# Causal attention with its diagonal cleared after the exponential on GpSimd, and state space inputs and step sizes in one program

## The diff under test

In `attend` the product that adds the triangle `below` to a diagonal tile of the shifted scores is gone. After the exponentials of a diagonal key tile, GpSimd sets their upper triangle to zero for four heads at once (128 x 512 f32), and `weigh` waits for that. In `state_space`, `scan_inputs` and `steps` become one program without loops. The B and C product of a chunk is issued after the input product of the next one; its bf16 parts are written straight into `bc`; buffers that exist twice are waited for one chunk later than before; the first polynomial step is a Square on ScalarE, and the polynomial lives in PSUM.

```diff
+        diagonal = lambda c, kt: c * TPC <= kt < (c + 1) * TPC
+        NDIAG = 2 * TPC
...
+                def clear(it, c, kt):
+                    pool.wait_ge(p_ready, it * NU + BASE[c] + (kt + 1) * G0 + 2)
+                    pool.sem_inc(pool_past, 1)
+                    lo = kt * P - c * CH
+                    block = probs[pv_of(c, kt) % 3][:, :, lo:lo + P]
+                    nc.gpsimd.affine_select(out=block, in_=block, compare_op=ALU.is_ge, fill=0.0, base=0,
+                                            pattern=[[0, G0], [1, P]], channel_multiplier=-1).then_inc(cleared, 1)
...
                 def body(it, side, follow):
+                    clear(it, 0, 0)
                     cut(it, 1)
                     if follow and later(it):
                         pool.wait_ge(pv_done, NPV * it)
                         pool.sem_inc(pool_past, 1)
                         fill(it + 1, 1 - side)
+                    for kt in range(1, TPC):
+                        clear(it, 0, kt)
                     if follow:
                         cut(it + 1, 0)
+                    for kt in range(TPC, TPB):
+                        clear(it, 1, kt)
...
-                    diag = q0 == kt * P
-                    last = nc.tensor.matmul(ps[:, bank, 0:n], k_rows[side][:, h, kt * P:(kt + 1) * P],
-                                            q_rows[side][:, c, h, q0 - c * CH:CH], start=True, stop=not diag)
-                    if diag:
-                        last = nc.tensor.matmul(ps[:, bank, 0:P], g["ident_bf"][:, :], below[:, :],
-                                                start=False, stop=True)
-                    last.then_inc(s2_ready, 1)
+                    nc.tensor.matmul(ps[:, bank, 0:n], k_rows[side][:, h, kt * P:(kt + 1) * P],
+                                     q_rows[side][:, c, h, q0 - c * CH:CH], start=True, stop=True).then_inc(s2_ready, 1)
                 def weigh(it, side, c, kt):
                     pe.wait_ge(p_ready, it * NU + BASE[c] + (kt + 1) * G0 + 2)
+                    if diagonal(c, kt):
+                        pe.wait_ge(cleared, NDIAG * it + kt + 1)
...
-        steps(nc, g, t)
         scan(nc, g, t)
...
+        fixing = lambda c: ps[:, BANK_F + 2 * (c % 2):BANK_F + 2 * (c % 2) + 2, :]
...
+                for c in range(NCH):
+                    side = c % 2
+                    pool.wait_ge(fix_step, NFIX * (c + 1))
+                    nc.gpsimd.tensor_tensor(log[side][:, :, :], log[side][:, :, :], fix[side][:, :, :],
+                                            ALU.add).then_inc(added, 1)
+                    pool.wait_ge(added, 2 * c + 1)
+                    pool.wait_ge(v_read, c + 1)
+                    nc.gpsimd.tensor_tensor(dt[:, :, at(c)], dt[:, :, at(c)], log[side][:, :, :], ALU.add).then_inc(added, 1)
...
+                def enter(c):
+                    if c:
+                        pe.wait_ge(x_copied, c)
+                        pe.wait_ge(z_copied, c)
+                    for k in range(4):
+                        last = nc.tensor.matmul(ps[:, BANK_X + k, :], L1A(w, "W_in")[:, k * P:(k + 1) * P], hT[:, at(c)],
+                                                start=True, stop=True)
+                    last.then_inc(xz_ready, 1)
+                def b_and_c(c):
+                    pe.wait_ge(x_copied, c + 1)
+                    if c >= 2:
+                        pe.wait_ge(cut, NCUT * (c - 2) + 2)
+                    for k in range(NH):
+                        last = nc.tensor.matmul(ps[0:96, BANK_BC + c % 2, :], L1A(w, "W_bc")[:, k * 96:(k + 1) * 96],
+                                                t["xs"][:, k, at(c)], start=(k == 0), stop=(k == NH - 1))
+                    last.then_inc(bc_ready, 1)
+                def step_size(c):
+                    if c >= 2:
+                        pe.wait_ge(v_read, c - 1)
+                    else:
+                        pe.wait_ge(x_copied, NCH)
+                        pe.wait_ge(z_copied, NCH)
+                    for half in range(NH):
+                        for k in range(NH):
+                            last = nc.tensor.matmul(ps[:, BANK_V + 2 * (c % 2) + half, :],
+                                                    L1A(w, "W_dt")[:, k * DI + half * P:k * DI + (half + 1) * P],
+                                                    t["xs"][:, k, at(c)], start=(k == 0), stop=(k == NH - 1))
+                    last.then_inc(v_ready, 1)
                 pe.wait_ge(g["l1a_loaded"], 16)
-                with pe.Fori(0, NCH) as c:
-                    rhs = hT[:, bass.ds(c * CH, CH)]
-                    pe.wait_ge(x_copied, c + 1)
-                    pe.wait_ge(z_copied, c + 1)
-                    for k in range(4):
-                        last = nc.tensor.matmul(ps[:, k, :], L1A(w, "W_in")[:, k * P:(k + 1) * P], rhs, start=True, stop=True)
-                    last.then_inc(xz_ready, 1)
-                    pe.wait_ge(x_copied, c + 2)
-                    pe.wait_ge(cut, 8 * c + 8)
-                    for k in range(NH):
-                        last = nc.tensor.matmul(ps[0:96, 4, :], L1A(w, "W_bc")[:, k * 96:(k + 1) * 96],
-                                                t["xs"][:, k, bass.ds(c * CH, CH)], start=(k == 0), stop=(k == NH - 1))
-                    last.then_inc(bc_ready, 1)
+                for c in range(NCH):
+                    enter(c)
+                    if c:
+                        b_and_c(c - 1)
+                b_and_c(NCH - 1)
+                for c in range(NCH):
+                    step_size(c)
...
+                def read(c):
+                    side = c % 2
+                    act.wait_ge(v_ready, c + 1)
+                    for half in range(NH):
+                        nc.scalar.activation(size[side][:, half, :], ps[:, BANK_V + 2 * side + half, :], ACT.Abs,
+                                             bias=L1A(w, "b_dt")[:, half:half + 1]).then_inc(abs_done, 1)
+                    for half in range(NH):
+                        last = nc.scalar.activation(dt[:, half, at(c)], ps[:, BANK_V + 2 * side + half, :], ACT.Relu,
+                                                    bias=L1A(w, "b_dt")[:, half:half + 1])
+                    last.then_inc(v_read, 1)
+                def decay(c):
+                    side = c % 2
+                    act.wait_ge(abs_done, 2 * (c + 1))
+                    if c >= 2:
+                        act.wait_ge(fix_step, NFIX * (c - 1))
+                    nc.scalar.activation(e[side][:, :, :], size[side][:, :, :], ACT.Exp, scale=-1.0).then_inc(e_done, 1)
+                def logs(c):
+                    side = c % 2
+                    act.wait_ge(e_done, c + 1)
+                    if c < 2:
+                        act.wait_ge(cut, NCUT * NCH)
+                    nc.scalar.activation(fixing(c), e[side][:, :, :], ACT.Square, bias=third[:, 0:1]).then_inc(squared, 1)
+                    if c >= 2:
+                        act.wait_ge(added, 2 * (c - 1))
+                    nc.scalar.activation(log[side][:, :, :], e[side][:, :, :], ACT.Ln, bias=1.0).then_inc(log_done, 1)
+                for c in range(NCH):
+                    read(c)
+                    decay(c)
+                    logs(c)
...
+                def keep_x(c):
                     dve.wait_ge(xz_ready, c + 1)
-                    nc.vector.tensor_copy(t["xs"][:, :, bass.ds(c * CH, CH)], ps[:, 0:2, :]).then_inc(x_copied, 1)
+                    nc.vector.tensor_copy(t["xs"][:, :, at(c)], ps[:, BANK_X:BANK_X + 2, :]).then_inc(x_copied, 1)
+                def pieces(c):
+                    src, left = ps[0:96, BANK_BC + c % 2, :], rest[c % 2]
+                    n = NCUT * c
+                    nc.vector.tensor_copy(t["bc"][0:96, at(c)], src).then_inc(cut, 1)
+                    nc.vector.tensor_tensor(left[:, :], src, t["bc"][0:96, at(c)], ALU.subtract).then_inc(cut, 1)
+                    dve.wait_ge(cut, n + 2)
+                    nc.vector.tensor_copy(t["bc"][0:64, at(c)], left[0:64, :]).then_inc(cut, 1)
+                    nc.vector.tensor_tensor(left[0:32, :], left[0:32, :], t["bc"][0:32, at(c)], ALU.subtract).then_inc(cut, 1)
+                    nc.vector.tensor_copy(t["bc"][0:32, at(c)], left[0:32, :]).then_inc(cut, 1)
+                def correct(c):
+                    x, f = e[c % 2][:, :, :], fixing(c)
+                    n = NFIX * c
+                    dve.wait_ge(squared, c + 1)
+                    nc.vector.scalar_tensor_tensor(f, f, 14.0 / 9.0, x, ALU.add, ALU.mult).then_inc(fix_step, 1)
+                    dve.wait_ge(fix_step, n + 1)
+                    nc.vector.scalar_tensor_tensor(f, f, -4.0, x, ALU.add, ALU.mult).then_inc(fix_step, 1)
+                    dve.wait_ge(fix_step, n + 2)
+                    nc.vector.scalar_tensor_tensor(f, f, -0.25, log[c % 2][:, :, :], ALU.mult, ALU.subtract).then_inc(fix_step, 1)
+                    dve.wait_ge(fix_step, n + 3)
+                    if c >= 2:
```

(121 more changed lines are left out.)

## The computation

```python
# layer 0: attention (b=4, s=1024, 16 heads of 8)
scores = einsum('bhqd,bhkd->bhqk', q, k) / sqrt(8)
scores = where(triu(ones(s, s), k=1), -inf, scores)
out = einsum('bhqk,bhkd->bhqd', softmax(scores), v)

# layer 1: state space (inner width 256, 16 states)
x_ssm, z = split(einsum('bld,ed->ble', x, W_in), 2, axis=-1)
B_mat = einsum('bld,nd->bln', x_ssm, W_B)
C_mat = einsum('bld,nd->bln', x_ssm, W_C)
dt = softplus(einsum('bld,ed->ble', x_ssm, W_dt) + b_dt)
y = selective_scan(x_ssm, A, B_mat, C_mat, dt) + x_ssm * D
out = einsum('ble,de->bld', y * silu(z), W_out) * sigmoid(output_gate)
```

## Where the time went without the edit

| what | us |
|---|---|
| time, median of three runs | 2983.28 |
| time of the profiled execution | 2979.54 |
| span of the profiled execution | 2977.7 |
| PE (TensorE) busy | 2379.4 (80%) |
| DVE (VectorE) busy | 1978.6 (66%) |
| ACT (ScalarE) busy | 1327.7 (45%) |
| POOL (GpSimd) busy | 1018.4 (34%) |

### Profiler output for the unedited kernel

One profiled execution on the slowest core, in us unless ns is written; L12 is line 12 of the kernel. 1 busy time (PEld: TensorE's weight loads), 2 busy tenths in 40 slices (PEclk: granted clock), 3 DMA queues, 4 the chain that ended last, 5 costly groups with the idle time before them and its releaser, 6 DMA issues. The chain is left out here.

```text
span 2977.7 us, 46092 instructions
## 1 busy us (share of the span) xinstructions
PE 2379.4 (80%) x14122; PEld 1162.6 (39%) x14170; DVE 1978.6 (66%) x3016; ACT 1327.7 (45%) x2837; POOL 1018.4 (34%) x790
## 2 busy tenths in 40 slices
PE   6499999995699999665577777847888787888877
PEld 3144444432443333221123323225555543555543
DVE  6777777763444444558898988956777535777733
ACT  3266666664322222214454554525555423555522
POOL 3311111110100000204565666636666324666611
PEclk9799999998699999887799999978999898999999
DMA  4300000000000000000000000010111000111101
GB/s 144 82 20 26 22 22 23 26 18 1 11 0 0 0 0 0 0 0 0 0 1 1 0 0 0 0 60 22 27 26 26 19 0 11 26 26 25 26 6 28
DMA packets 45027, 54.15 MB, mean 18 GB/s; under 512 B 8400, under 2 KB 36048, under 8 KB 44496
## 3 DMA queue, kind: packets, MB, share of 16 engines
q1 hardware_dynamic: 44880, 52.26, 6.5%
HBM read 25.63 MB, written 9.44 MB: 12 GB/s over the span
## 5 line engine op out<-in xcount | busy, mean ns | idle before, releaser
L786 DVE TENSOR_REDUCE at_pm<-ps 128x1 f32<-128x512 f32 (+3 forms) x768 | 391.9, 553 | 126.1 <-PE ps L617 79.8
L753 ACT ACTIVATE at_p<-ps 128x512 f32<-128x512 f32 (+3 forms) x768 | 350.5, 488 | 193.0 <-PE ps L639 146.2
L1483 POOL TENSOR_TENSOR sc_seen<-hT 128x1024 f32<-128x1024 f32 x128 | 300.9, 2351 | 184.3 <-DVE hT L1539 158.9
L1539 DVE TENSOR_TENSOR_SCAN hT<-sc_decay,ps 128x1024 f32<-128x1024 f32 x128 | 292.7, 2287 | 19.3 <-ACT sc_decay L1447 12.5
L1384 PE MATMUL ps<-sc_seen,ident 128*128 128x512 f32 x512 | 265.3, 643 | 36.3 <-POOL sc_seen L1483 27.3
L617 PE MATMUL ps<-at_k,at_q 125*128 125x512 bf16 (+3 forms) x768 | 251.4, 330 | 42.5 <-DMA at_k<-qk_parts 33.8
L636 PE MATMUL ps<-at_q,at_k 128*128 128x512 bf16 (+3 forms) x720 | 234.6, 327 | 17.4 <-ACT at_p L753 6.9
L1103 ACT ACTIVATE mi_gate<-ps,w_odd 128x512 f32<-128x512 f32 (+1 forms) x136 | 93.6, 689 | 331.4 <-PE ps L1062 315.1
L1698 POOL TENSOR_TENSOR la_t<-la_t 128x1024 f32<-128x1024 f32 x64 | 150.4, 2350 | 243.3 <-DVE la_t L1946 243.3
L1452 ACT ACTIVATE hT<-ps 128x1024 f32<-128x1024 f32 x128 | 131.1, 1024 | 220.2 <-POOL sc_seen L1483 122.1
L1860 ACT ACTIVATE la_p<-ps,la_nm 128x128 f32<-128x128 f32 x512 | 182.5, 382 | 92.7 <-DVE la_nm L1918 92.7
(11 more groups left out here) (289 smaller groups left out, 4980.9 us busy)
## 6 DMA issues: line engine op xcount, KB each, us to landing
la_vs<-la_v SPq DMA_DIRECT2D x128, 128.0 KB, 2.3
qk_parts<-pj_piece SPq DMA_DIRECT2D x56, 128.0 KB, 2.4
w_odd<-in_w_l1f SPq DMA_DIRECT2D x1, 4361.0 KB, 13.2
at_k<-qk_parts SPq DMA_DIRECT2D x32, 128.0 KB
w_odd<-in_w_l0f SPq DMA_DIRECT2D x1, 3313.5 KB, 16.1
at_q<-qk_parts SPq DMA_DIRECT2D x32, 96.0 KB
resid<-in_x SPq DMA_DIRECT2D x4, 512.0 KB, 7.3
at_q<-qk_parts SPq DMA_DIRECT2D x32, 64.0 KB
```

Source lines behind the costliest of these rows:

```text
L753: nc.scalar.activation(probs[pv_of(c, kt) % 3][:, h, lo:CH], ps[:, BANK_S2 + u % 2, 0:CH - lo], ACT.Exp, scale=HD0 ** -0.5).then_inc(p_rea ...
L786: nc.vector.tensor_reduce(part_max[side][:, c, h * TPC + qt % TPC, k0 // CH:k0 // CH + 1], ps[:, BANK_S1 + u % SCORES, 0:n], axis=AX.X, op ...
L1483: nc.gpsimd.tensor_tensor(seen[n % 2][:, :], state[n % 2], c_rows[n % 2], ALU.mult).then_inc(weighed, 1)
L1539: nc.vector.tensor_tensor_scan(state[n % 2], decay[n % 2][:, :], flat(BANK_PUSH), 0.0, ALU.mult, ALU.add).then_inc(scanned, 1)
```

## Measured

Change in run time: -2.4%.

The changed kernel takes 2911.71 us (median of four runs, 2909.33 to 2913.1) against 2983.22 us, a ratio of 0.976 with a 95% interval of 0.9744 to 0.9775. 71.5 us are gone. The prediction said 2909 us.

What follows compares the result with a forecast made beforehand. The prediction held that tight waits, with no engine full, bound the state space stage, and TensorE led attention. Saving 68 us in the stage and 6 net in attention took 2983 to 2909 us, range 2892 to 2926.

Steps and rivals of the forecast that it cites:

- What the step sizes were bound by: State space, second program: no engine full; ScalarE's logarithm waits 4.64 us every chunk for GpSimd's add of the chunk before.
- The new pace: Step sizes in the merged program: ScalarE bounds the eight chunks, 36.47 us and eight squares make 45, with waits 48.
- the tail behind it: End of the merged state space program: two VectorE products and two GpSimd adds, 8 us.
- that sum: Whole kernel: 2983 us less 68 from the state space stage and 6 from attention gives 2909 us.
- its 6: Attention: 6 us net saved, from 18 us for the masks against 12 us of waiting for clears.
- The first half: Entering half of the merged program: TensorE back to back, 51.40 us shrinking to about 44, with 48 allowed for VectorE.
- Sum of the stage: State space stage: 108 us in place of 178, of which 68 us are taken as saved.
- The masks: Attention: 512 mask products of 0.05 us cost 28 us at most, partly hidden behind exponentials, so 18 us saved.
- The waits for the clears: Attention, second key tile of each iteration: weighing waits 0.8 us for GpSimd's clear, 12 us in 16 iterations.

## Looking back

### Why the prediction was right in its number and wrong about what bound the step sizes

The main cause of the 71.5 us is the state space program: with it alone the kernel took 2909.55 us against 2984.01, a ratio of 0.9754, the whole of the result (0.976), and in the full change its stage shrank by 72.2 us, from 177.9 to 105.7. The largest piece that one run shows is the polynomial in PSUM: with it alone moved back to SBUF, 22.6 of the 71.5 us were lost. The new order of B and C carries 12.0 us of the stage. The changed attention alone gave a ratio of 0.9996, no difference that its interval can tell.

- **What the step sizes were bound by (wrong).** The prediction said that no engine is full there and that ScalarE's logarithm waits for GpSimd's add of the chunk before, because each wait asks for one chunk too many. VectorE was full: 59.81 of 63 us in the steady state, since two of its five products took 3.24 and 3.25 us beside GpSimd's adds and the rest 1.22. With only the polynomial moved to PSUM in the kernel before, no wait changed, one product fell to 1.23 us, a chunk from 10.56 to 8.58 us, and the kernel from 2984.01 to 2967.54. With the polynomial alone moved back to SBUF after the change, the kernel took 2934.35 us, 22.6 more. The waits had the same reach before and after, the adds of the chunk before the last, and the wait of 4.64 us stands before six of the eight logarithms, not before every one. The Trainium skill, page "SBUF — State Buffer", section "Who interferes with whom", says that a VectorE instruction with two SBUF inputs contends with a GpSimd instruction that reads SBUF, that whoever came first holds the pair of ports which both share for the whole instruction, and that an instruction with one SBUF input at most, outside the modes that use two ports, does not contend. By that rule a product with an operand in PSUM stays at its own length, and the traces agree: 1.23 us. They also agree that the first to come is not slowed (1.22 us for the product that started before the add, and then 3.27 in place of 2.35 for the add).
- **The new pace (right).** The prediction took ScalarE as the next limit, 36.47 us of work and eight squares of 1.06 us. It worked 5.38 us a chunk without idle time, 43 us for eight, where 48 were forecast; the tail behind it took 9.2 us for 8. The new time was built up from the work of the engine that would bound it, and not by taking waits off the old one, so the wrong reason for the old pace did not enter it.
- **Luck in the number.** Nothing in that sum rests on the place of the polynomial: with VectorE's products at 1.2 us anywhere, it gives the same 2909 us for a polynomial in SBUF. That kernel took 2934.35 us, above the top of the forecast range (2926). The number held because the change also moved the polynomial to PSUM, for which the prediction had no term. Smaller misses cancelled too: the stage gave 4 us more than the 68 taken, attention less than its 6, and the scan behind was 3.5 us longer in the trace.
- **The first half (right, with one wait missed).** TensorE was to run nearly back to back in 48 us. Its part took 49.6 us in place of 81.2, busy 44.58, at a granted clock of 0.93. The 5.0 us without work are one wait that the prediction did not have: the first chunk's copy stands behind VectorE's product for the gain, 3.71 us. With B and C put back behind their own input product the stage took 12.0 us more, all of it in this half (61.6 us). The other 19.6 us were not taken apart by a run. By the traces, most of them lie in the even stretch, where a chunk took 8.59 us before and 6.71 in the old order: the split of B and C takes 3.0 us in place of 4.2, and the copy of the next chunk no longer waits for it. Two more things can carry the rest. The first copy comes 7.4 us into the stage in place of 9.8. And before, where TensorE had stood idle 2.8 to 3.8 us ahead of a B and C product, every other input product took 4.5 to 4.6 us (granted clock 0.76 from 1293.9 to 1301.0 us), where it took 3.60 at a granted clock of 1.00 in the chunks between; after the change all from the third on took 3.60.
- **Sum of the stage.** 108 us in place of 178 were counted and 68 taken as saved; the traces show 105.7 in place of 177.9.
- **Attention (direction open, terms too large).** The masks were put at 18 us, under a bound of 28; 512 products of 0.05 us make 25.6. The waits for the clears were put at 12, as 0.8 us in each of 16 iterations. With masks and clears both gone the kernel took 2971.19 us, so the masks are worth 12.8 us; with the clears it took 2979.33, so 8.1 us go back, and in its trace TensorE stands idle for clears 8.0 us in 13 waits. By the length of the stage in the traces 12.5 us are won and 11 go back. The place was right: 12 of the 13 waits are at the second key tile, where GpSimd first splits the maxima and fills the values. A net of 6 us was forecast, and 4.7 lie between the medians, within noise; by the stage it is 1.5, while the unchanged attention alone varied from 615.3 to 621.2 us.

### What to carry to other kernels

Before calling an engine idle in a stage, take its busy share over the steady state and compare the lengths of equal instructions: 78% over the program was 95% inside, and equal products of 1.2 and 3.2 us were the sign of two engines in each other's way. Where VectorE and GpSimd must work side by side on SBUF, try one operand of each VectorE instruction in PSUM: here each such product took 1.22 to 1.23 us. A number that comes true does not show its reason: here the same sum would have missed the kernel with the polynomial in SBUF by 25 us. Build a forecast from the engine that will bound the new order; a wait in front of an engine that is not the bottleneck tells little about what it would give back.

### What the runs showed of the hardware

- A VectorE product of 128x1024 f32 with both inputs in SBUF took 2.97 to 3.28 us when GpSimd's add had started before it, and 1.22 to 1.23 us otherwise; with one input in PSUM it took 1.23 us beside the same add. Writing to PSUM while reading SBUF twice did not help (3.25 us).
- The add on GpSimd took 2.35 us, 2.9 to 3.2 us when a VectorE product with two SBUF inputs had been held up by the add before, and 3.27 us when such a product was running at its start. So the loss falls on both engines.
- TensorE's input product (8 matmuls of 512 columns) took 3.60 us at a granted clock of 1.00, the level of 2.4 GHz. In the kernel before it took 4.5 to 4.6 us where TensorE had stood idle 2.8 to 3.8 us ahead of the B and C product just before it, and in the changed kernel 6.71 us after 5.0 us idle (granted clock 0.54 from 1264 to 1271 us, close to the level of 1.2 GHz). In the old order of B and C, with 1.32 us idle a chunk from the fourth chunk on, it took 3.60.
- GpSimd's selection over 128x512 f32 took 0.637 us, inside the 0.5 to 0.7 us estimated from the 3.87 us of the selection over 4096 columns.
- The same scan code took 524.5 and 531.2 us in the traces of two kernels. Differences of some us in a whole kernel need the stage's own length beside them.
